# Gated cross-attention block, end of the kernel: norms of the last two tiles one by one, and the last tile's final step in two column halves stored by two queues

## The chip, the cores and the metric

The kernel runs on one core of one Trainium2 chip. The metric is the device time of one execution in microseconds (us); lower is better.

## The reference

The inputs are x (4 batches of 512 rows and 512 columns, float32), a context of 4 x 512 x 256, two scalar gates and small weights. What is computed, batch by batch:

```
q, k   = ctx @ Wq.T + bq, ctx @ Wk.T + bk                  # 512 x 128
att    = softmax(q @ k.T, axis=-1)                         # 512 x 512
y      = x + tanh(g_xattn) * (layernorm(x) @ att.T)
out    = (layernorm(y) @ weight) * scale                   # the "ffn", 512 x 512
v      = max(norm of a row of out, 1e-7)
out    = out * tanh(v) / (v + 1e-7)
out    = out * min(0.99 / max(norm of that row, 1e-7), 1)
result = y + tanh(g_ffn) * out
```

For each row the last three steps boil down to one factor, min(tanh(v) / (v + 1e-7), 0.99 / v), times the gate. A row's norm must be known over all 512 columns before any of its columns can be finished.

## The kernel before

Each batch b (0 to 3) has four tiles l (0 to 3) of 128 rows by 512 columns. All work on a tile has rows on the 128 partitions. Each engine's order of work over all tiles is written out by hand, one call per line; the engines meet only at counting semaphores. With a batch's attention done, a tile goes through these steps:

- `attend` (TensorE, into `pv_ps`), `add_attention` (VectorE, L707, into `y_rows`), `stats_y` and `moments_y` (VectorE), `rstd_y` and `norm_z` (GpSimd), `z_hi` (ScalarE) and `z_lo` (VectorE), which cut the float32 value into two float16 parts.
- `turn_z`: SyncE (SP) issues the transposing DMA.
- `ffn` (TensorE): 12 matmuls of 128x128 by 128x512 (`split_product`, L993 to L995) into one of three banks `ffn_ps`. The tile number n = 4b + l picks the bank, and `ffn` waits for `final` of tile n - 3.
- `square` (ScalarE, L486): squares the bank and sums each row into `sq_sum`; the sum is written by a second instruction, ACTIVATION_READ_ACCUMULATOR.

The row factor is then worked out for two tiles at a time; h is 0 for tiles 0 and 1 of a batch, and 1 for tiles 2 and 3:

- `norm_o(b, h)` (GpSimd, L323): waits for `square` of both tiles, and raises the two columns of `sq_sum` to the power 0.5.
- `clamp_v` (VectorE, L725 and L726), `tanh_o` (ScalarE, L491), `invert_v` (VectorE, L731 and L733), `factor_o` (VectorE, L742, and L747 once for each tile, into `f_all`).
- `final(b, l)` (VectorE, L753): one instruction over 128x512 for each tile, which reads `ffn_ps`, `f_all` and `y_rows` and writes `y_rows`.
- `store(b, l)` (SP, L170): waits for `final` of the tile and issues one DMA of 256 KB, 128 rows of 2 KB, to the output.

The lists end like this. TensorE: `ffn(3,0)`, `ffn(3,1)`, `ffn(3,2)`, `ffn(3,3)`. ScalarE: `square(3,1)`, `tanh_o(3,0)`, `square(3,2)`, `square(3,3)`, `tanh_o(3,1)`. GpSimd: `norm_o(3,0)`, `norm_o(3,1)`. VectorE: factor for tiles 0 and 1, `final(3,0)`, `final(3,1)`, factor for tiles 2 and 3, `final(3,2)`, `final(3,3)`. SP: the four stores of batch 3, then a wait for every store of the kernel (L259). ScalarE issues DMAs only at the very start (weights, biases and gates, L507 to L512).

Of the kernel before, what the change touches and what calls it, by code (L numbers as in the profile page):

```python
# [10 lines left out]
ALU = mybir.AluOpType  # L11
ACT = mybir.ActivationFunctionType
# [14 lines left out]
def gated_block(nc, x, ctx, g_xattn, g_ffn, wq, bq, wk, bk, w, scale, out):  # L27
    P = 128
    B, S, N = x.shape
    C = ctx.shape[2]  # L30
    D = wq.shape[0]
    T = S // P
    CT = C // P
    assert (B, T, CT, D, N, S) == (4, 4, 2, P, T * P, T * P)
    LAST = B - 1

    with ExitStack() as stack:  # L37
# [64 lines left out]
        def qk_bank(b, i):  # L102
            return (ffn_ps[0], ffn_ps[2])[i] if b == 1 else (front_ps[2], front_ps[0])[i]

        def energy_bank(b, m):
            return (front_ps[1], front_ps[2], front_ps[0], ffn_ps[1] if b < 2 else front_ps[1])[m]

# [28 lines left out]
        @block.sync  # L136
        def _(sp):
            def load_ctx(b):
                sp.dma_start(ctx_rows[:, b, :, :], ctx[b].rearrange("(t p) c -> p t c", p=P)).then_inc(ctx_in[b], 16)

            def load_x(b, l):
                sp.dma_start(x_rows[:, b, l, :], x[b, l * P:(l + 1) * P, :]).then_inc(x_in[b][l], 16)

            def load_weights():
                sp.dma_start(ws_rows[:, :, :], w.rearrange("(t p) n -> p t n", p=P)).then_inc(w_in, 16)
                sp.dma_start(scale_all[:, :], scale.rearrange("(a n) -> a n", a=1).to_broadcast([P, N])).then_inc(scale_in, 16)

            def turn_x(b, l):
                sp.wait_ge(x_lo_done, T * b + l + 1)
                if b > 1:  # L150
                    sp.wait_ge(pv_done, T * (b - 2) + l + 1)
                sp.dma_start_transpose(xt[b % 2][:, l, :, :], x_parts[:, l, :, :].rearrange("p h n -> p (h n)"))\
                  .then_inc(xt_in[l], 16)

            def turn_p(b, m):
                sp.wait_ge(p_lo_done, T * b + m + 1)
                if b > 1:
                    sp.wait_ge(pv_done, T * (b - 1))
                sp.dma_start_transpose(pt[b % 2][:, :, m * P:(m + 1) * P], p_parts[:, m, :, :].rearrange("p h n -> p (h n)"))\
                  .then_inc(pt_in[m], 16)  # L160

            def turn_z(b, l):
                sp.wait_ge(z_lo_done, T * b + l + 1)
                if b > 0:
                    sp.wait_ge(ffn_done, T * (b - 1) + l + 1)
                sp.dma_start_transpose(zt[:, l, :, :], z_parts[:, l, :, :].rearrange("p h n -> p (h n)")).then_inc(zt_in[l], 16)

            def store(b, l):
                sp.wait_ge(final_done, T * b + l + 1)
                sp.dma_start(out[b, l * P:(l + 1) * P, :], y_rows[b % 2][:, l, :]).then_inc(stored[b][l], 16)  # L170

            load_ctx(0)
            load_x(0, 0)
            load_x(0, 1)
            load_ctx(1)
            load_x(0, 2)
            load_weights()
            load_x(0, 3)
            turn_x(0, 0)
            turn_x(0, 1)  # L180
            load_x(1, 0)
            load_x(1, 1)
            load_x(1, 2)
            turn_p(0, 0)
            turn_p(0, 1)
            turn_p(0, 2)
            turn_p(0, 3)
            load_x(1, 3)
            load_ctx(2)
            turn_x(0, 2)  # L190
            load_x(2, 0)
            load_x(2, 1)
            turn_x(0, 3)
            load_x(2, 2)
            turn_z(0, 0)
            turn_p(1, 0)
            turn_z(0, 1)
            turn_p(1, 1)
            turn_p(1, 2)
            turn_p(1, 3)  # L200
            turn_x(1, 0)
            load_x(2, 3)
            turn_x(1, 1)
            load_x(3, 0)
            load_ctx(3)
            turn_x(1, 2)
            turn_x(1, 3)
            turn_p(2, 0)
            turn_z(0, 2)
            load_x(3, 1)  # L210
            turn_p(2, 1)
            turn_p(2, 2)
            turn_z(0, 3)
            turn_x(2, 0)
            turn_p(2, 3)
            load_x(3, 2)
            turn_x(2, 1)
            turn_x(2, 2)
            store(0, 0)
            load_x(3, 3)  # L220
            turn_z(1, 0)
            store(0, 1)
            turn_z(1, 1)
            turn_z(1, 2)
            store(0, 2)
            turn_x(2, 3)
            turn_z(1, 3)
            store(0, 3)
            turn_p(3, 0)
            store(1, 0)  # L230
            turn_p(3, 1)
            turn_z(2, 0)
            turn_z(2, 1)
            turn_p(3, 2)
            store(1, 1)
            turn_p(3, 3)
            turn_x(3, 0)
            turn_x(3, 1)
            store(1, 2)
            turn_x(3, 2)  # L240
            turn_z(2, 2)
            turn_x(3, 3)
            store(1, 3)
            turn_z(2, 3)
            turn_z(3, 0)
            turn_z(3, 1)
            store(2, 0)
            store(2, 1)
            turn_z(3, 2)
            store(2, 2)  # L250
            turn_z(3, 3)
            store(2, 3)
            store(3, 0)
            store(3, 1)
            store(3, 2)
            store(3, 3)
            for b in range(B):
                for l in range(T):
                    sp.wait_ge(stored[b][l], 16)  # L259

        @block.gpsimd
        def _(pool):
# [55 lines left out]
                                   ALU.add, ALU.mult).then_inc(zn_done, 1)  # L318

            def norm_o(b, h):  # L320
                c, n = slice(2 * h, 2 * h + 2), 2 * b + h + 1
                pool.wait_ge(sq_done, 2 * n)
                pool.tensor_tensor(norm[:, b, c], sq_sum[:, b, c], half[:, :], ALU.pow).then_inc(norm_done, 1)  # L323

            pool.memset(ident[:, :], 0.0).then_inc(ident_done, 1)
            pool.memset(half[:, :], 0.5).then_inc(consts_done, 1)
# [90 lines left out]
            norm_z(3, 3)  # L417
            norm_o(3, 0)
            norm_o(3, 1)

        @block.scalar
        def _(act):
# [64 lines left out]
                               accum_out=sq_sum[:, b, l:l + 1]).then_inc(sq_done, 1)  # L487

            def tanh_o(b, h):
                act.wait_ge(v_done, 2 * (2 * b + h) + 1)  # L490
                act.activation(v_tanh[:, b, 2 * h:2 * h + 2], v_pair[:, b, 0, 2 * h:2 * h + 2], ACT.Tanh).then_inc(v_tanh_done, 1)  # L491

            def weights_hi(j):
                act.wait_ge(w_factor_done, 1)
# [164 lines left out]
            square(3, 1)  # L659
            tanh_o(3, 0)  # L660
            square(3, 2)
            square(3, 3)
            tanh_o(3, 1)

        @block.vector
        def _(dve):
# [35 lines left out]
            def add_attention(b, l):  # L702
                n = T * b + l
                dve.wait_ge(pv_done, n + 1)
                if b > 1:
                    dve.wait_ge(stored[b - 2][l], 16)
                dve.scalar_tensor_tensor(out=y_rows[b % 2][:, l, :], in0=pv_ps[n % 2][:, :], scalar=y_gate[:, 0:1],  # L707
                                         in1=x_rows[:, b, l, :], op0=ALU.mult, op1=ALU.add).then_inc(y_done, 1)
# [11 lines left out]
                dve.tensor_tensor(z_parts[:, l, 1, :], zn[:, l % 2, :], z_parts[:, l, 0, :], ALU.subtract).then_inc(z_lo_done, 1)  # L720

            def clamp_v(b, h):
                c, n = slice(2 * h, 2 * h + 2), 2 * b + h + 1
                dve.wait_ge(norm_done, n)
                dve.tensor_scalar(v_pair[:, b, 0, c], norm[:, b, c], NORM_EPS, None, ALU.max).then_inc(v_done, 1)  # L725
                dve.tensor_scalar(v_pair[:, b, 1, c], norm[:, b, c], NORM_EPS, NORM_EPS, ALU.max, ALU.add).then_inc(v_done, 1)  # L726

            def invert_v(b, h):
                c, n = slice(2 * h, 2 * h + 2), 2 * b + h + 1
                dve.wait_ge(v_done, 2 * n)  # L730
                dve.reciprocal(v_inv[:, b, :, c], v_pair[:, b, :, c]).then_inc(v_inv_done, 1)  # L731
                dve.wait_ge(v_inv_done, n)
                dve.tensor_scalar(f_clip[:, b, c], v_inv[:, b, 0, c], MAX_NORM, None, ALU.mult).then_inc(f_clip_done, 1)  # L733
# [2 lines left out]


            def factor_o(b, h):
                c, n = slice(2 * h, 2 * h + 2), 2 * b + h + 1
                dve.wait_ge(v_inv_done, n)  # L740
                dve.wait_ge(v_tanh_done, n)
                dve.tensor_tensor(f_exp[:, b, c], v_tanh[:, b, c], v_inv[:, b, 1, c], ALU.mult).then_inc(f_exp_done, 1)  # L742
                dve.wait_ge(f_clip_done, n)
                dve.wait_ge(f_exp_done, n)
                dve.wait_ge(f_gate_done, 1)
                for l in (2 * h, 2 * h + 1):
                    dve.tensor_scalar(f_all[:, b, l:l + 1], f_exp[:, b, l:l + 1], f_clip[:, b, l:l + 1], f_gate[:, 0:1],  # L747
                                      ALU.min, ALU.mult).then_inc(f_done, 1)

            def final(b, l):  # L750
                n = T * b + l
                dve.wait_ge(f_done, n + 1)
                dve.scalar_tensor_tensor(out=y_rows[b % 2][:, l, :], in0=ffn_ps[n % 3][:, :], scalar=f_all[:, b, l:l + 1],  # L753
                                         in1=y_rows[b % 2][:, l, :], op0=ALU.mult, op1=ALU.add).then_inc(final_done, 1)

            def weights_max():
                dve.wait_ge(ws_done, T)
# [227 lines left out]
            invert_v(3, 1)  # L985
            factor_o(3, 1)
            final(3, 2)
            final(3, 3)

        @block.tensor  # L990
        def _(pe):
# [180 lines left out]
```

## Time and profile before

| what | value |
|---|---|
| time, median of 3 runs | 140.59 us (140.58 to 140.81) |
| time of the profiled execution | 140.98 us |
| its span, first to last instruction | 138.9 us |
| TensorE busy | 122.3 us, 88% of the span |
| VectorE, ScalarE, GpSimd busy | 105.1, 84.2, 78.5 us |
| mean granted TensorE clock | 0.987 of full speed |
| store of a tile, issue to landing, median of 16 | 2.4 us |

The span is measured between the first and the last instruction of the program; the device time holds some 2.1 us more (140.98 less 138.9). The table is read as follows: TensorE is busy most of the time, so the body of the kernel runs at its pace; what stands after its last matmul is a tail in which it is idle, and that tail has to be read from the trace instruction by instruction.

### The profile page before, as it was taken

The page shows a single profiled execution, that of the slowest core. Times are in us where ns is not written, and L with a number is a line of the kernel's source. Part 1 is how long each engine was busy: PE and PEld are TensorE (multiplying, and loading weights), DVE is VectorE, ACT ScalarE, POOL GpSimd, SP SyncE. Part 2 cuts the span into 40 slices and gives each one's busy share as a digit, 9 for nine tenths or more (in the row PEclk, how much of TensorE's full clock was granted, in tenths as well). Part 3 has the DMA queues.
Part 4 walks back from the last instruction along what each step waited for, and adds up shares of the span by engine and source line. Part 5 has one row for each costly group of instructions (what it writes and reads, how often), then busy time and mean ns, then how long its engine had stood idle before and what let it go on. Part 6 is the DMA issues. An engine that isn't in the chain of part 4 may idle for free. (4 is left out here: it accounts for less than half of the span.)

```text
span 138.9 us, 2040 instructions
## 1 busy us (share of the span) xinstructions
PE 122.3 (88%) x547; PEld 62.5 (45%) x547; DVE 105.1 (76%) x239; ACT 84.2 (61%) x208; POOL 78.5 (57%) x148
## 2 busy tenths in 40 slices
PE   6789799959999998899997999999979999997900
PEld 2448584624556463465543544444334444442300
DVE  0174998699999997699968799698965696774442
ACT  0536399778999989588538489649208206242220
POOL 2045929762789245969999177962693544642020
PEclk9999999999999999999999999999999999999995
DMA  4979875999609999989499854689997942819404
GB/s 93 315 263 376 159 230 109 177 250 220 138 29 187 187 183 302 167 164 235 85 170 258 255 110 121 129 217 185 213 194 187 225 94 56 221 50 256 172 0 151
DMA packets 58954, 24.77 MB, mean 178 GB/s; under 512 B 51904, under 2 KB 54208, under 8 KB 58944
## 3 DMA queue, kind: packets, MB, share of 16 engines
q1 hardware_dynamic: 58080, 24.39, 75.9%
q10 hardware_dynamic: 864, 0.26, 1.1%
q8 instruction: 4, 0.07, 0.2%
q14 instruction: 6, 0.05, 0.1%
HBM read 7.87 MB, written 4.19 MB: 87 GB/s over the span
## 5 line engine op out<-in xcount | busy, mean ns | idle before, releaser
L993 PE MATMUL ffn_ps<-w_hi,zt 128*128 128x512 f16 x64 | 24.3, 379 | 2.0 <-DVE y_rows L753 0.9
L993 PE MATMUL pv_ps<-pt,xt 128*128 128x512 f16 x64 | 24.3, 380 | 1.7 <-DMA xt<-x_parts 1.6
L994 PE MATMUL pv_ps<-pt,xt 128*128 128x512 f16 x64 | 24.3, 379 | 0.0
L995 PE MATMUL pv_ps<-pt,xt 128*128 128x512 f16 x64 | 24.3, 379 | 0.0
L995 PE MATMUL ffn_ps<-w_lo,zt 128*128 128x512 f16 x64 | 24.2, 379 | 0.0
L994 PE MATMUL ffn_ps<-w_hi,zt 128*128 128x512 f16 x64 | 24.2, 379 | 0.0
L479 ACT ACTIVATE z_parts<-zn 128x512 f16<-128x512 f32 x16 | 10.0, 626 | 12.4 <-POOL zn L317 12.4
L293 POOL TENSOR_SCALAR xn<-x_rows,x_nm,x_rstd 128x512 f32<-128x512 f32 x16 | 15.0, 937 | 3.3 <-DVE x_parts L700 2.9
L473 ACT ACTIVATE x_parts<-xn 128x512 f16<-128x512 f32 x16 | 10.0, 623 | 11.0 <-POOL xn L293 10.9
L317 POOL TENSOR_SCALAR zn<-y_rows,y_nm,y_rstd 128x512 f32<-128x512 f32 x16 | 15.5, 969 | 1.9 <-issue 1.5
L486 ACT ACTIVATE squares<-ffn_ps,f_unit 128x512 bf16<-128x512 f32 x16 | 10.8, 677 | 6.8 <-PE ffn_ps L995 6.7
L700 DVE TENSOR_TENSOR x_parts<-xn,x_parts 128x512 f16<-128x512 f32 x16 | 10.9, 682 | 4.8 <-ACT x_parts L473 4.8
L323 POOL TENSOR_TENSOR norm<-sq_sum,half 128x2 f32<-128x2 f32 x8 | 5.6, 697 | 15.2 <-ACT squares L486 15.2
L720 DVE TENSOR_TENSOR z_parts<-zn,z_parts 128x512 f16<-128x512 f32 x16 | 11.0, 687 | 3.7 <-ACT z_parts L479 3.6
L707 DVE SCALAR_TENSOR_TENSOR y_rows<-pv_ps,y_gate,x_rows 128x512 f32<-128x512 f32 x16 | 11.9, 742 | 2.4 <-PE pv_ps L995 2.3
L687 DVE SCALAR_TENSOR_TENSOR p_parts<-probs,p_factor,p_parts 128x512 f16<-128x512 f32 x16 | 12.2, 771 | 0.4 <-ACT p_parts L452 0.4
L441 ACT ACTIVATE probs<-front_ps,neg_max 128x512 f32<-128x512 f32 x14 | 9.4, 675 | 4.7 <-DVE neg_max L679 4.7
L305 POOL TENSOR_SCALAR y_ve<-y_mv 128x1 f32<-128x1 f32 x16 | 4.8, 300 | 13.0 <-DVE y_mv L716 12.3
L993 PEld LDWEIGHTS ffn_ps<-w_hi,zt 128*128 128x128 f16 x64 | 6.2, 97 | 12.2 <-issue 3.6
L753 DVE SCALAR_TENSOR_TENSOR y_rows<-ffn_ps,f_all,y_rows 128x512 f32<-128x512 f32 x16 | 11.7, 740 | 0.0
L452 ACT ACTIVATE p_parts<-probs,p_factor 128x512 f16<-128x512 f32 x16 | 11.3, 714 | 0.1
L712 DVE BATCH_NORM_STATS2 y_bn<-y_rows 128x6 f32<-128x512 f32 x16 | 11.0, 690 | 0.2
(108 smaller groups left out, 249.4 us busy)
## 6 DMA issues: line engine op xcount, KB each, us to landing
x_rows<-in_x SPq DMA_DIRECT2D x16, 256.0 KB, 3.4
out<-y_rows SPq DMA_DIRECT2D x16, 256.0 KB, 2.4
ctx_rows<-in_ctx SPq DMA_DIRECT2D x4, 512.0 KB, 5.4
ws_rows<-in_L_ffn_weight SPq DMA_DIRECT2D x1, 1024.0 KB, 10.0
scale_all<-in_L_ffn_scale SPq DMA_DIRECT2D x1, 256.0 KB, 10.1
xt<-x_parts SPq DMA_TRANSPOSE x16, 3.3
pt<-p_parts SPq DMA_TRANSPOSE x16, 3.3
zt<-z_parts SPq DMA_TRANSPOSE x16, 3.2
```

The lines of the kernel that those rows point to most:

```text
L293: pool.tensor_scalar(xn[:, l % 2, :], x_rows[:, b, l, :], x_nm[:, b, l:l + 1], x_rstd[:, b, l:l + 1], ALU.add, ALU.mult).then_inc(xn_done, 1)
L317: pool.tensor_scalar(zn[:, l % 2, :], y_rows[b % 2][:, l, :], y_nm[:, b, l:l + 1], y_rstd[:, b, l:l + 1], ALU.add, ALU.mult).then_inc(zn_d ...
L452: act.activation(p_parts[:, m, 0, :], probs[:, m, :], ACT.Copy, scale=p_factor[:, b, m:m + 1]).then_inc(p_hi_done, 1)
L687: dve.scalar_tensor_tensor(out=p_parts[:, m, 1, :], in0=probs[:, m, :], scalar=p_factor[:, b, m:m + 1], in1=p_parts[:, m, 0, :], op0=ALU.m ...
L700: dve.tensor_tensor(x_parts[:, l, 1, :], xn[:, l % 2, :], x_parts[:, l, 0, :], ALU.subtract).then_inc(x_lo_done, 1)
L707: dve.scalar_tensor_tensor(out=y_rows[b % 2][:, l, :], in0=pv_ps[n % 2][:, :], scalar=y_gate[:, 0:1], in1=x_rows[:, b, l, :], op0=ALU.mult ...
L712: dve.bn_stats(y_bn[:, b, l, :], y_rows[b % 2][:, l, :]).then_inc(y_bn_done, 1)
L720: dve.tensor_tensor(z_parts[:, l, 1, :], zn[:, l % 2, :], z_parts[:, l, 0, :], ALU.subtract).then_inc(z_lo_done, 1)
L753: dve.scalar_tensor_tensor(out=y_rows[b % 2][:, l, :], in0=ffn_ps[n % 3][:, :], scalar=f_all[:, b, l:l + 1], in1=y_rows[b % 2][:, l, :], o ...
L993: pe.matmul(dst, lhs_hi, rhs_hi, start=start, stop=False)
L994: pe.matmul(dst, lhs_lo, rhs_hi, start=False, stop=False)
L995: return pe.matmul(dst, lhs_hi, rhs_lo, start=False, stop=stop)
```

## The change

Four edits, and one wait:

- `norm_group(b, h)` gives the columns of a group and its number. For batches 0 to 2 the groups stay pairs of tiles. In batch 3 they are tiles 0 and 1 together, tile 2 alone, and tile 3 alone. `norm_o`, `clamp_v`, `tanh_o`, `invert_v` and `factor_o` take their columns from it, and the lists get the third group. ScalarE runs `tanh_o(3,1)` between `square(3,2)` and `square(3,3)`.
- `final(3,3)` becomes `final_half(3,3,0)` and `final_half(3,3,1)`, of 128x256 each.
- The store of the last tile becomes two DMAs of 128 rows of 1 KB: the first half is issued by ScalarE after the first half of the final step, the second by SP after the second.
- SP waits for 32 instead of 16 on the last tile's store semaphore.
- `add_attention(0,0)` waits for `y_gate` as well.

```diff
+        def norm_group(b, h):
+            first, after = ((0, 2), (2, 3), (3, 4))[h] if b == LAST else (2 * h, 2 * h + 2)
+            return slice(first, after), 2 * b + h + 1
@@ SP
+            def store_second_half(b, l):
+                sp.wait_ge(final_done, T * b + l + 2)
+                sp.dma_start(out[b, l * P:(l + 1) * P, N // 2:N], y_rows[b % 2][:, l, N // 2:N]).then_inc(stored[b][l], 16)
-            store(3, 3)
+            store_second_half(3, 3)
-                    sp.wait_ge(stored[b][l], 16)
+                    sp.wait_ge(stored[b][l], 32 if (b, l) == (LAST, T - 1) else 16)
@@ GpSimd
             def norm_o(b, h):
-                c, n = slice(2 * h, 2 * h + 2), 2 * b + h + 1
-                pool.wait_ge(sq_done, 2 * n)
-                pool.tensor_tensor(norm[:, b, c], sq_sum[:, b, c], half[:, :], ALU.pow).then_inc(norm_done, 1)
+                c, n = norm_group(b, h)
+                pool.wait_ge(sq_done, T * b + c.stop)
+                pool.tensor_tensor(norm[:, b, c], sq_sum[:, b, c], half[:, 0:c.stop - c.start], ALU.pow).then_inc(norm_done, 1)
             norm_o(3, 0)
             norm_o(3, 1)
+            norm_o(3, 2)
@@ ScalarE
+            def store_first_half(b, l):
+                act.wait_ge(final_done, T * b + l + 1)
+                act.dma_start(out[b, l * P:(l + 1) * P, 0:N // 2], y_rows[b % 2][:, l, 0:N // 2]).then_inc(stored[b][l], 16)
             square(3, 2)
+            tanh_o(3, 1)
             square(3, 3)
-            tanh_o(3, 1)
+            tanh_o(3, 2)
+            store_first_half(3, 3)
@@ VectorE
             def add_attention(b, l):
+                if n == 0:
+                    dve.wait_ge(y_gate_done, 1)
+            def final_half(b, l, h):
+                n, c = T * b + l, slice(h * N // 2, (h + 1) * N // 2)
+                dve.wait_ge(f_done, n + 1)
+                dve.scalar_tensor_tensor(out=y_rows[b % 2][:, l, c], in0=ffn_ps[n % 3][:, c], scalar=f_all[:, b, l:l + 1],
+                                         in1=y_rows[b % 2][:, l, c], op0=ALU.mult, op1=ALU.add).then_inc(final_done, 1)
             final(3, 2)
-            final(3, 3)
+            clamp_v(3, 2)
+            invert_v(3, 2)
+            factor_o(3, 2)
+            final_half(3, 3, 0)
+            final_half(3, 3, 1)
```

`clamp_v`, `tanh_o`, `invert_v` and `factor_o` change in the same way as `norm_o`: their columns and their number come from `norm_group`.

## Rows read from the trace of the kernel before

**Rows 1.** Timeline, TensorE, the last matmul: start, duration (us), engine, line, tiles.
```profile
131.72 0.38 PE L995 MATMUL ffn_ps<-w_lo,zt 128*128 128x512 f16 x1
```

**Rows 2.** Timeline, ScalarE, end of the kernel; in brackets the idle time before.
```profile
129.85 0.19 ACT L486 ACTIVATION_READ_ACCUMULATOR squares<-ffn_ps,f_unit 128x1 f32 x1
132.14 0.69 ACT L486 ACTIVATE squares<-ffn_ps,f_unit 128x512 bf16<-128x512 f32 x1 [2.09 <-PE ffn_ps L995]
132.72 0.19 ACT L486 ACTIVATION_READ_ACCUMULATOR squares<-ffn_ps,f_unit 128x1 f32 x1
133.92 0.20 ACT L491 ACTIVATE v_tanh<-v_pair 128x2 f32<-128x2 f32 x1 [1.01 <-DVE v_pair L725]
```

**Rows 3.** Timeline, GpSimd, end of the kernel.
```profile
132.99 0.69 POOL L323 TENSOR_TENSOR norm<-sq_sum,half 128x2 f32<-128x2 f32 x1 [5.76 <-ACT squares L486]
```

**Rows 4.** Timeline, VectorE, end of the kernel.
```profile
133.72 0.17 DVE L725 TENSOR_SCALAR v_pair<-norm 128x2 f32<-128x2 f32 x1 [3.86 <-POOL norm L323]
...
134.28 0.16 DVE L742 TENSOR_TENSOR f_exp<-v_tanh,v_inv 128x2 f32<-128x2 f32 x1
134.54 0.46 DVE L747 TENSOR_SCALAR f_all<-f_exp,f_clip,f_gate 128x1 f32<-128x1 f32 x2
134.91 1.40 DVE L753 SCALAR_TENSOR_TENSOR y_rows<-ffn_ps,f_all,y_rows 128x512 f32<-128x512 f32 x2
```

**Rows 5.** Timeline, SP's DMA issues: three of the last four stores.
```profile
129.23 0.33 SPq L170 DMA_DIRECT2D out<-y_rows  x1
...
135.68 0.33 SPq L170 DMA_DIRECT2D out<-y_rows  x1
...
136.34 0.33 SPq L170 DMA_DIRECT2D out<-y_rows  x1
```

**Rows 6.** DMA issues around 136.34: size of each, us from issue to landing.
```profile
out<-y_rows SPq DMA_DIRECT2D x1, 256.0 KB, 2.0
```

**Rows 7.** Instructions of the program's end (L37): ns min/median/max, first and last start.
```profile
L37 SPq COMPARE_BRANCH  x1: 41/41/41, 138.5 to 138.5; - x1
```

**Rows 8.** Groups by line and form: busy us, mean ns; idle before. GpSimd powers of one column.
```profile
L282 POOL TENSOR_TENSOR x_rstd<-x_ve,minus_half 128x1 f32<-128x1 f32 x16 | 10.0, 623 | 1.0
L309 POOL TENSOR_TENSOR y_rstd<-y_ve,minus_half 128x1 f32<-128x1 f32 x16 | 8.7, 546 | 0.0
```

**Rows 9.** Groups by line and form, VectorE: one tile's factor, and one operation in three widths.
```profile
L679 DVE TENSOR_REDUCE neg_max<-front_ps 128x1 f32<-128x512 f32 x14 | 9.3, 683 | 1.3 <-PE front_ps L995 1.3
...
L747 DVE TENSOR_SCALAR f_all<-f_exp,f_clip,f_gate 128x1 f32<-128x1 f32 x16 | 3.6, 269 | 0.8
...
L758 DVE TENSOR_REDUCE w_max<-ws_rows 128x1 f32<-128x2048 f32 x1 | 2.3, 2286 | 1.2 <-POOL ws_rows L300 1.2
...
L766 DVE TENSOR_REDUCE w_max_all<-ffn_ps 128x1 f32<-128x128 f32 x1 | 0.3, 281 | 0.0
```

**Rows 10.** Windows: busy us of each engine, granted clock, DMA share, GB/s.
```profile
130.00:130.10 0.10, 0.10 (x2) 0.09 (x1) 0.00 (x0) 0.04 (x1) 0.00 (x0) 1.00 0.38 143
...
136.50:137.00 0.50, 0.00 (x0) 0.00 (x0) 0.00 (x0) 0.00 (x0) 0.00 (x0) 0.50 0.97 365
137.75:138.00 0.25, 0.00 (x0) 0.00 (x0) 0.00 (x0) 0.00 (x0) 0.00 (x0) 0.50 0.59 213
```

**Rows 11.** Windows at the start of the kernel, where DMAs carry rows of 1 KB.
```profile
1.70:2.30 0.60, 0.60 (x3) 0.18 (x2) 0.00 (x0) 0.00 (x0) 0.00 (x0) 1.00 1.29 154
...
3.00:3.60 0.60, 0.60 (x3) 0.16 (x2) 0.00 (x0) 0.00 (x0) 0.00 (x0) 1.00 1.00 338
```

**Rows 12.** Instructions on the tile y_gate: ns min/median/max, first and last start (us).
```profile
L707 DVE SCALAR_TENSOR_TENSOR y_rows<-pv_ps,y_gate,x_rows x16: 732/742/752, 32.8 to 120.4; 128x512 f32<-128x512 f32 x16
L505 ACT ACTIVATE y_gate<-tanh_gates x1: 203/203/203, 26.1 to 26.1; 128x1 f32<-128x1 f32 x1
```

**Rows 13.** DMA issues at the start: landing of ScalarE's two 128 KB loads, us.
```profile
wqk_rows<-in_L_xattn_Wq ACTq DMA_DIRECT2D x1, 128.0 KB, 3.0
wqk_rows<-in_L_xattn_Wk ACTq DMA_DIRECT2D x1, 128.0 KB, 4.4
```

More of the change, by code:

```diff
@@ L489, in tanh_o @@
             def tanh_o(b, h):
-                act.wait_ge(v_done, 2 * (2 * b + h) + 1)
-                act.activation(v_tanh[:, b, 2 * h:2 * h + 2], v_pair[:, b, 0, 2 * h:2 * h + 2], ACT.Tanh).then_inc(v_tanh_done, 1)
+                c, n = norm_group(b, h)
+                act.wait_ge(v_done, 2 * n - 1)
+                act.activation(v_tanh[:, b, c], v_pair[:, b, 0, c], ACT.Tanh).then_inc(v_tanh_done, 1)
+            def store_first_half(b, l):
+                act.wait_ge(final_done, T * b + l + 1)
+                act.dma_start(out[b, l * P:(l + 1) * P, 0:N // 2], y_rows[b % 2][:, l, 0:N // 2]).then_inc(stored[b][l], 16)
             def weights_hi(j):
@@ L722, in clamp_v @@
             def clamp_v(b, h):
-                c, n = slice(2 * h, 2 * h + 2), 2 * b + h + 1
+                c, n = norm_group(b, h)
                 dve.wait_ge(norm_done, n)
@@ L728, in invert_v @@
             def invert_v(b, h):
-                c, n = slice(2 * h, 2 * h + 2), 2 * b + h + 1
+                c, n = norm_group(b, h)
                 dve.wait_ge(v_done, 2 * n)
@@ L738, in factor_o @@
             def factor_o(b, h):
-                c, n = slice(2 * h, 2 * h + 2), 2 * b + h + 1
+                c, n = norm_group(b, h)
                 dve.wait_ge(v_inv_done, n)
@@ L745, in factor_o @@
                 dve.wait_ge(f_gate_done, 1)
-                for l in (2 * h, 2 * h + 1):
+                for l in range(c.start, c.stop):
                     dve.tensor_scalar(f_all[:, b, l:l + 1], f_exp[:, b, l:l + 1], f_clip[:, b, l:l + 1], f_gate[:, 0:1],
```

## The prediction

> **What bounds the kernel now.** The page's busy times come first: TensorE is busy 88% of the span, so the body goes at its pace. The diff touches nothing that TensorE waits for, so the place to read is the end. The chain of waits gives the order there, and the timelines of the single engines give the times; the reader is to see a relay in which one engine works and the others wait.
>
> The last matmul starts at 131.72 [rows 1]. ScalarE squares the bank from 132.14 and has the row sums at 132.72 + 0.19 = 132.91 [rows 2]. GpSimd takes the root of two columns from 132.99 to 133.68 [rows 3]; it had waited 5.76 us, since both sums must be there, although tile 2's was ready at 129.85 + 0.19 = 130.04 [rows 2]. VectorE's small steps run from 133.72, the two factors from 134.54, the two finals from 134.91 to 136.31 [rows 4]. SP issues the store of tile 2 at 135.68 and that of tile 3 at 136.34 [rows 5]. The last store lands 2.0 us after its issue, at 138.34 [rows 6], and the program's end follows at 138.5 [rows 7], 0.4 us before the end of the span. So from the last matmul 7.2 us pass in which every piece of the relay is on the path, and a piece made shorter shortens the time one for one, until something else is late.
>
> **The change part by part.**
>
> *The root of one column.* GpSimd's power of one column takes 0.546 us in one place and 0.623 in another [rows 8], against 0.69 for two [rows 3]. The bounds are a saving of 0.07 and of 0.14, none at all if the root differed from both. I take 0.14: the row of 0.546 stands in the same stretch, where nothing else runs beside it. VectorE then begins at 133.58 instead of 133.72.
>
> *The small steps.* `clamp_v`, `tanh_o`, `invert_v` and the product take as long for one column as for two: the whole stretch from 133.72 to 134.54 is made of instructions of 0.16 to 0.2 us [rows 2, 4], which is a fixed price. I take no saving; the bounds are 0 and 0.05. There is one factor instead of two: the final started 134.91 - 134.54 = 0.37 after the first factor [rows 4]; now it starts after one of 0.27 [rows 9] and a hand-over of 0.02 (an estimate: the last final's end at 136.31 and the issue that waited for it at 136.34 lie 0.03 apart, [rows 4, 5]), so 0.29. That saves 0.08, with 0 and 0.1 as bounds.
>
> *The finals.* Tile 2's final leaves the path. Before, two finals took 1.40 us [rows 4], each 0.74 and the second 0.66 after the first. Now there are two halves. No row shows this operation at 256 columns. The reduction in three widths gives the slope: (2286 - 683) / 1536 = 1.044 ns a column, and (683 - 281) / 384 = 1.047 [rows 9]. So a half takes 0.74 - 256 x 1.045 ns = 0.475 us, and the second starts 0.66 - 0.267 = 0.39 after the first. Together 0.87 instead of 1.40: 0.53 saved. The bounds are 0.6 saved (half of 0.74 each and the overlap) and none (each half as dear as a whole). I take 0.53, the slope being the same between both pairs of widths.
>
> Up to here: 0.14 + 0.08 + 0.53 = 0.75. The second half is finished at 136.31 - 0.75 = 135.56 and the first at 135.56 - 0.39 = 135.17.
>
> *Tile 2 by itself.* Its steps fit in the gap. Sum at 130.04, root of 0.55 until about 130.7, then 0.8 for the small steps, factor and final: the final ends near 132.5, and VectorE is needed next at 133.58. On ScalarE, `tanh_o(3,1)` is now ahead of `square(3,3)`, which is on the path. It would run near 130.9 for 0.2 us, and the square starts only at 132.14 after 2.09 us idle [rows 2]: 1.0 us of cover. Without it the wait would cost what the tanh is late, one for one. Behind `final(3,2)` nothing but the last tile is queued on VectorE. Store of tile 2 is issued near 132.5 instead of 135.68 and has landed by 134.6, before the last tile's data starts. It was not free before: its 256 KB at 365 GB/s [rows 10] are 0.72 us of all 16 engines, and it started only 0.66 before the last store, so the last one's data began just as it ended.
>
> *The stores.* A store has three parts. From issue to first data: the store of 129.23 [rows 5] moves from about 130.06, since the window 130.00 to 130.10 is 0.38 busy [rows 10], so 0.83 us. Data: 0.72 for 256 KB. From last data to landing: the last data moves at about 137.75 + 0.25 x 0.59 = 137.90 [rows 10], landing is at 138.34, so 0.44. The sum, 1.99, answers to the 2.0 [rows 6]. For a half the first and last part stay, and the data is 131 KB in packets of 1 KB. The nearest row with such packets and the engines full runs at 338 GB/s [rows 11], so 0.39 us; the other row of that size, ScalarE's first load, runs at 154 GB/s [rows 11], which would make 0.85. I take 0.39, since the slow row is the first transfer of the program, with little queued behind it. So a half lands 0.83 + 0.39 + 0.44 = 1.66 after its issue. First half: issued by ScalarE at 135.19, data 136.02 to 136.41. Second: issued by SP at 135.58, data 136.41 to 136.80, landing at 137.24. The two transfers just don't overlap; the engines' total of 0.78 us from 136.02 gives the same end. 138.34 - 137.24 = 1.10, that is 0.76 from the earlier issue and 0.34 from the shorter transfer. The bounds for the second term are 0.36 gained (half of 0.72) and 0.36 lost (both halves at 0.72).
>
> The Trainium skill speaks against the two queues: "DMA: Bandwidth & Descriptors", section "Issuing engines are not separate DMA queues", says that DMAs from ScalarE, SyncE and GpSimd end on the same 16 engines and that another issuing engine saves only the time of the issue. No run shows that yet for stores. By the rule alone the sum would lose its 0.34; by the rows the gain isn't bandwidth but that the first half's bytes are gone when the second's start.
>
> *What costs nothing.* The added wait for `y_gate`: that tile is written at 26.1 + 0.2 us and first read at 32.8 [rows 12], so it is met 6.5 us early; one more semaphore wait on VectorE there costs a hand-over of some 0.03 us at most, in front of the first `add_attention`, far from the end. ScalarE's DMA issue has nothing behind it on that engine.
>
> **The sum.** Span 138.9 - 1.10 = 137.8; the profiled time would be 140.98 - 1.10 = 139.88. The profiled execution was 0.39 above the median of the runs, so the median becomes 140.59 - 1.10 = 139.49, and I say 139.5 us.
>
> **The rivals.**
>
> *A. The split itself brings nothing.* The last store takes 2.0 us whatever it carries: fixed parts and interleaving eat the 0.34. For it: the last store's 2.0 is already less than the 2.4 that is the median of the 16 stores, and no store of half the size has been seen. Against: its data part is plainly 0.72 long in the windows [rows 10]. The gain would be 0.76, the time 139.8. The rule of the Trainium skill given above points this way.
>
> *B. Packets cost by number, not by size.* 128 packets of 1 KB take the 0.72 that 128 of 2 KB take. Both halves then need 1.44 from 136.02, so 137.46 + 0.44 = 137.90, a gain of 0.44 and a time of 140.15. For it: 154 GB/s in the first row of [rows 11]. Against: 338 in the second.
>
> *C. ScalarE's queue is slow, and the time gets longer.* Its 128 KB loads landed 3.0 and 4.4 us after issue [rows 13]. If the first half landed as these did, it would be at 135.19 + 3.0 = 138.19 (gain 0.15, no change that can be told) or + 4.4 = 139.59 (1.25 longer, 141.8). It decides from a landing of 3.15 us on, since 135.19 + 3.15 = 138.34. Against: those were the first DMAs of the program, with several megabytes asked for beside them by SP, and at the end the engines are empty.
>
> *D. The change doesn't do what it says:* the last tile's final waits for something else than its own norm, for instance a late `tanh_o(3,1)` holding up `square(3,3)`. The cover of 1.0 us speaks against it. If it were used up, most of the 0.75 would stay; I give it no share of its own.
>
> **How the numbers follow.** Forecast 0.70, its own range 139.2 to 139.75. A 0.14. B 0.08. C 0.08, half of it no change and half slower. The range 139.1 to 140.2 takes in the forecast, A and B, and leaves C and the far ends of the bounds out. A measurement of this kernel tells about 0.2%, 0.28 us, from no change: faster needs 140.31 or less. Forecast, A and nearly all of B are faster: 0.91. Same 0.05, slower 0.04.
>
> **What would show it.** GpSimd's roots in batch 3: three instead of two, the last of about 0.55 us, right after the last accumulator read. `tanh_o(3,1)` done a microsecond before `square(3,3)`. TensorE unchanged until its last matmul. Two finals of 128x256 of about 0.475 us, 0.39 apart. SP's last issue 0.76 earlier against the last matmul, and its landing about 1.65 later; ScalarE's landing not after SP's. Landing of 2.0 for the half would be A, data of 1.4 us at the end B, SP waiting for ScalarE's half C. I am wrong altogether if the last matmul moves, or if SP's last wait ends later than 138.

## The result and the profile after

The changed kernel takes 139.62 us (median of 20 runs, 139.21 to 141.15) against 140.59 us before (20 runs, 140.06 to 142.53). The ratio is 0.9932, its 95% interval 0.9907 to 0.9956: faster by 0.7%, or 0.97 us. 139.5 was forecast, 1.09 us under the median before.

Two further timings, each beside the kernel before on the same chip, gave ratios of 0.9939 (0.9913 to 0.9966) and 0.9938 (0.9914 to 0.9961).

The two profiled spans, 138.9 and 137.1, differ by more: 1.8 us. So the first thing to do is to part the span at TensorE's last matmul, which stands ahead of all the edits at the end of the kernel. This is the end of the timeline of the kernel after (start, duration in us, engine, line, tiles, idle time before):

```profile
130.17 0.20 ACT L502 ACTIVATE v_tanh<-v_pair 128x1 f32<-128x1 f32 x1 [0.84 <-DVE v_pair L744]
...
131.00 0.38 PE L1025 MATMUL ffn_ps<-w_lo,zt 128*128 128x512 f16 x1
...
131.07 0.75 DVE L772 SCALAR_TENSOR_TENSOR y_rows<-ffn_ps,f_all,y_rows 128x512 f32<-128x512 f32 x1
...
131.41 0.69 ACT L496 ACTIVATE squares<-ffn_ps,f_unit 128x512 bf16<-128x512 f32 x1 [1.04 <-PE ffn_ps L1025]
132.00 0.19 ACT L496 ACTIVATION_READ_ACCUMULATOR squares<-ffn_ps,f_unit 128x1 f32 x1
132.27 0.55 POOL L332 TENSOR_TENSOR norm<-sq_sum,half 128x1 f32<-128x1 f32 x1 [2.32 <-ACT squares L496]
132.85 0.15 DVE L744 TENSOR_SCALAR v_pair<-norm 128x1 f32<-128x1 f32 x1 [1.03 <-POOL norm L332]
...
133.38 0.16 DVE L761 TENSOR_TENSOR f_exp<-v_tanh,v_inv 128x1 f32<-128x1 f32 x1
133.63 0.27 DVE L766 TENSOR_SCALAR f_all<-f_exp,f_clip,f_gate 128x1 f32<-128x1 f32 x1
133.94 0.88 DVE L779 SCALAR_TENSOR_TENSOR y_rows<-ffn_ps,f_all,y_rows 128x256 f32<-128x256 f32 x2
134.46 0.35 ACTq L506 DMA_DIRECT2D out<-y_rows  x1
134.84 0.33 SPq L179 DMA_DIRECT2D out<-y_rows  x1
```

The last two stores, from the DMA issues after 134.4 (size, us from issue to landing):

```profile
out<-y_rows ACTq DMA_DIRECT2D x1, 128.0 KB, 1.8
out<-y_rows SPq DMA_DIRECT2D x1, 128.0 KB, 1.7
```

SP's branch at the program's end (first and last start):

```profile
L37 SPq COMPARE_BRANCH  x1: 41/41/41, 136.7 to 136.7; - x1
```

Counted from the start of the last matmul (131.72 in [rows 1], 131.00 here), the relay of the two kernels reads:

| event, us after the start of the last matmul | before | forecast | after |
|---|---|---|---|
| row sums of tile 3 ready [rows 2] | 1.19 | 1.19 | 1.19 |
| root starts [rows 3] | 1.27 | 1.27 | 1.27 |
| first small step [rows 4] | 2.00 | 1.86 | 1.85 |
| factor starts [rows 4] | 2.82 | 2.68 | 2.63 |
| finals on the path start [rows 4] | 3.19 | 2.97 | 2.94 |
| last final ends [rows 4] | 4.59 | 3.84 | 3.82 |
| SP's last issue [rows 5] | 4.62 | 3.86 | 3.84 |
| last landing [rows 6] | 6.66 | 5.52 | 5.57 |
| end of the span | 7.14 | 6.04 | 6.06 |

The tail, from that matmul to the end of the span, went from 7.14 to 6.06 us, 1.09 less; 1.10 was forecast. The views print spans and landings to 0.1 us, which is too coarse here: a tail worked out from a printed span can be wrong by 0.05, and a difference of two by 0.1. The traces hold them to 0.001 us (spans of 138.863 and 137.054, last landings 2.035 and 1.722 after the issue), and the tails and landings in the table and below are worked out from these. The texts set down before the runs use tails from printed spans, 7.18 and 6.10. The gain of 1.09 is made of 0.774 from the earlier issue of the last store and 0.313 from its shorter landing. (The forecast's 5.52 starts from a landing of 2.0, that is from 6.62 before.)

The other 0.72 us lie ahead of the last matmul. Repeated profiles show below that this part changes from one execution to the next. That is also why the timings can't confirm the tail's 1.09 closely: the medians fell by 0.97, 0.73 and 0.84 us in the three comparisons, each less than 1.09, though all three intervals have room for it.

### The profile page after: what moved, and what is told of

It reads as the page before. It is cut to its first block and busy times, and to the rows that moved or that the text cites. A ratio compares the mean times of both kernels' runs of the same rounds, so it can differ in the third digit from the quotient of the medians.

```text
span 137.1 us, 2051 instructions
## 1 busy us (share of the span) xinstructions
PE 122.4 (89%) x546; PEld 62.7 (46%) x547; DVE 106.1 (77%) x245; ACT 84.4 (62%) x209; POOL 78.9 (58%) x149
## 5 line engine op out<-in xcount | busy, mean ns | idle before, releaser
L332 POOL TENSOR_TENSOR norm<-sq_sum,half 128x2 f32<-128x2 f32 (+1 forms) x9 | 6.0, 664 | 14.7 <-ACT squares L496 14.7
L772 DVE SCALAR_TENSOR_TENSOR y_rows<-ffn_ps,f_all,y_rows 128x512 f32<-128x512 f32 x15 | 11.0, 741 | 0.0
```

## The experiments

Every kernel below was profiled, and its tail read in the same way. In the runs marked "timed" it also ran in turns with the kernel before.

**1. Norms one by one, nothing halved** (timed).

```diff
-            store_second_half(3, 3)
+            store(3, 3)
-            store_first_half(3, 3)
-            final_half(3, 3, 0)
-            final_half(3, 3, 1)
+            final(3, 3)
```

> The norms of the last two tiles one by one, as in the change, but the last tile's final in one piece of 512 columns and its store as one DMA of SP. The tail is read from the start of the last matmul to the end of the span: 7.18 us before (131.72 to 138.9), 6.10 in the change (131.00 to 137.1). Theory of the prediction (the pieces add up): the final starts 2.94 after the last matmul as in the change, takes 0.74, is issued at +3.70, lands 2.0 later, and the end is 0.56 behind: a tail of 6.27, so 0.91 of the 1.08 gained come from the norms and only 0.17 from the halves. Time about 0.91 under before, 139.7. Rival (the halves carry the 0.53 and 0.34 that the prediction gave them): a tail of 6.10 + 0.53 + 0.34 = 6.97, time 140.4.

Last matmul at 131.60, span 137.8, tail 6.21. Ratio 0.9925 (0.9897 to 0.9954). SP's last wait goes back to 16 in this kernel. The timeline shows one final, from +2.95, and the DMA issues show that its store lands after 2.0:

```profile
134.55 0.75 DVE L771 SCALAR_TENSOR_TENSOR y_rows<-ffn_ps,f_all,y_rows 128x512 f32<-128x512 f32 x1
...
135.33 0.33 SPq L175 DMA_DIRECT2D out<-y_rows  x1
```

```profile
out<-y_rows SPq DMA_DIRECT2D x1, 256.0 KB, 2.0
```

So 0.93 of the 1.09 us come from the norms alone, as the theory had it (0.91), and the halves add 0.15. The rival's 6.97 is out. The 0.15 stand in the tails only, which repeat to 0.01 us. The timings don't show them: on the same chip the median was 139.81 (7 runs) here and 140.32 (10 runs) for the change, and the intervals of their ratios overlap.

**2. Halves and two queues, norms in pairs as before** (timed).

```diff
-            first, after = ((0, 2), (2, 3), (3, 4))[h] if b == LAST else (2 * h, 2 * h + 2)
-            return slice(first, after), 2 * b + h + 1
+            return slice(2 * h, 2 * h + 2), 2 * b + h + 1
...
-            tanh_o(3, 1)
             square(3, 3)
-            tanh_o(3, 2)
+            tanh_o(3, 1)
```

The third calls of `norm_o`, `clamp_v`, `invert_v` and `factor_o` go as well.

> The last tile's final in two halves and the two stores on two queues, but the norms of the last two tiles together as before. Theory: tile 2's final and its 256 KB store stay just ahead. The second half ends 0.13 later than before (two instructions instead of one), and the DMA engines have 0.72 + 0.78 us of data from tile 2's start on, so the last data comes at +6.30 against the last matmul, and the tail is 6.30 + 0.44 + 0.56 = 7.3, against 7.18 before: no gain, about 0.1 lost, time 140.6 to 140.7. Rival (a half store is worth its 0.34 whatever stands before it): a tail of 7.18 + 0.13 - 0.34 = 6.97, time 140.4.

Last matmul at 131.46, span 138.7, tail 7.22, so 0.08 longer than before, where 0.1 was expected. Ratio 1.0022 (0.9992 to 1.0052), no difference that timing can tell. On the timeline of VectorE tile 2's final still stands in front, and the windows at the end (the last two columns are the DMA share and GB/s) show the DMA engines full until 137.75, that is +6.29, where 6.30 was expected:

```profile
134.66 0.74 DVE L770 SCALAR_TENSOR_TENSOR y_rows<-ffn_ps,f_all,y_rows 128x512 f32<-128x512 f32 x1
135.31 0.87 DVE L777 SCALAR_TENSOR_TENSOR y_rows<-ffn_ps,f_all,y_rows 128x256 f32<-128x256 f32 x2
```

```profile
137.50:137.70 0.20, 0.00 (x0) 0.00 (x0) 0.00 (x0) 0.00 (x0) 0.00 (x0) 0.50 0.97 343
137.70:137.80 0.10, 0.00 (x0) 0.00 (x0) 0.00 (x0) 0.00 (x0) 0.00 (x0) 0.50 0.46 144
```

The halves by themselves bring nothing: the DMA engines are then kept busy from tile 2's store on, and packets of 1 KB take a little longer than packets of 2 KB. The two edits of the change aren't two gains that add up; the second has its gain only when the first has cleared the way.

**3. Both halves from one queue** (timed).

```diff
+                sp.dma_start(out[b, l * P:(l + 1) * P, 0:N // 2], y_rows[b % 2][:, l, 0:N // 2]).then_inc(stored[b][l], 16)
@@ SP
+            store_first_half(3, 3)
             store_second_half(3, 3)
@@ ScalarE
-            store_first_half(3, 3)
```

> The change, but both halves are issued by SP, one behind the other; ScalarE issues nothing at the end. Theory: SP is idle, its issue of the first half takes 0.33 and the second half is finished 0.38 after the first, so the second issue is not held up and the tail stays 6.10 within 0.05; the second queue is worth nothing. Rival (the second queue matters: the issue of the second half waits behind the first, or one queue works its packets in order): a tail longer by 0.1 to 0.35, and a landing of 1.8 to 2.0 instead of 1.7.

Last matmul at 131.65, span 137.8, tail 6.14. Ratio 0.9917 (0.9885 to 0.9950). The tail is 0.09 longer than the change's 6.06. The theory allowed 0.05 and the rival asked for 0.1 at least; the landing of the second half, 1.81 after its issue against 1.72 in the change, is what the rival named. SP's two issues of this kernel, and the windows in which the first half's data ends and the second's begins:

```profile
135.11 0.33 SPq L179 DMA_DIRECT2D out<-y_rows  x1
135.50 0.42 SPq L183 DMA_DIRECT2D out<-y_rows  x1
```

```profile
136.20:136.30 0.10, 0.00 (x0) 0.00 (x0) 0.00 (x0) 0.00 (x0) 0.00 (x0) 0.50 0.98 328
136.30:136.40 0.10, 0.00 (x0) 0.00 (x0) 0.00 (x0) 0.00 (x0) 0.00 (x0) 0.50 0.51 154
136.40:136.50 0.10, 0.00 (x0) 0.00 (x0) 0.00 (x0) 0.00 (x0) 0.00 (x0) 0.50 0.58 195
136.50:136.60 0.10, 0.00 (x0) 0.00 (x0) 0.00 (x0) 0.00 (x0) 0.00 (x0) 0.50 0.95 328
...
136.80:136.90 0.10, 0.00 (x0) 0.00 (x0) 0.00 (x0) 0.00 (x0) 0.00 (x0) 0.50 0.37 113
```

The same stretch of the change, with two queues, has no such dip:

```profile
135.30:135.40 0.10, 0.00 (x0) 0.00 (x0) 0.00 (x0) 0.00 (x0) 0.00 (x0) 1.00 0.52 184
...
135.70:135.80 0.10, 0.00 (x0) 0.00 (x0) 0.00 (x0) 0.00 (x0) 0.00 (x0) 1.00 1.01 328
...
136.10:136.20 0.10, 0.00 (x0) 0.00 (x0) 0.00 (x0) 0.00 (x0) 0.00 (x0) 1.00 0.31 93
```

The second issue isn't held up (it starts 0.39 after the first, as the second half is finished 0.38 to 0.39 after the first), but it takes 0.42 instead of 0.33, and its data comes about 0.1 later, behind two windows at half load. The last data has moved at 136.84, +5.19, and in the change at 136.13, +5.13. By these shares the second queue is worth about 0.06 us, by landing and tail 0.09, the same 0.09 by which the second issue is longer. "Worth nothing" was wrong by that much, and timing can't see it. This agrees with the rule of the Trainium skill that was weighed in the prediction ("DMA: Bandwidth & Descriptors", "Issuing engines are not separate DMA queues").

**4. Halves of the final, one whole store** (profile only).

```diff
-                sp.dma_start(out[b, l * P:(l + 1) * P, N // 2:N], y_rows[b % 2][:, l, N // 2:N]).then_inc(stored[b][l], 16)
+                sp.dma_start(out[b, l * P:(l + 1) * P, :], y_rows[b % 2][:, l, :]).then_inc(stored[b][l], 16)
-            store_first_half(3, 3)
```

> The change with the last final still in two halves on VectorE, but one store of 256 KB issued by SP after the second half. Theory (a transfer's length counts at the end): the issue comes 3.84 after the last matmul as in the change, lands 2.0 later instead of 1.7, so the tail is 6.10 + 0.3 = 6.4, longer than the 6.20 of the kernel with norms alone, whose final in one piece ended 0.14 earlier. Rival A of the prediction (a store's landing does not depend on its size): 6.10.

SP's last wait is for 16 again. Last matmul at 131.15, span 137.5, tail 6.34. SP's issue is at 135.00, so at +3.85 as in the change, and the landing takes 2.0 instead of 1.7. With the norms done one by one, the halves cost 0.13 on VectorE (6.34 against 6.21 of experiment 1) and win 0.28 in the transfer (6.34 against 6.06). Rival A of the prediction, a landing that does not depend on the size, falls.

**5. Tile 2's tanh behind the last square** (profile only).

```diff
-            tanh_o(3, 1)
             square(3, 3)
+            tanh_o(3, 1)
             tanh_o(3, 2)
```

> The change with tanh_o(3,1) put back behind square(3,3) on ScalarE, all else kept. Theory: tile 2's tanh then runs at +1.2 against the last matmul instead of at -0.83, its final from about +2.0 instead of +0.07, and the last tile's small steps, in VectorE's order behind it, start at about +2.7 instead of +1.85: a tail of 6.9, most of the gain lost. Rival (VectorE has room for tile 2's final anywhere in the gap): 6.10.

Last matmul at 131.91, span 138.7, tail 6.81. VectorE now waits 1.81 us for the tanh of tile 2, and tile 3's first small step, ready at +1.85 in the change, starts only when tile 2's final lets it, at 134.53, which is +2.62:

```profile
133.00 0.19 ACT L502 ACTIVATE v_tanh<-v_pair 128x1 f32<-128x1 f32 x1
...
133.29 0.16 DVE L761 TENSOR_TENSOR f_exp<-v_tanh,v_inv 128x1 f32<-128x1 f32 x1 [1.81 <-ACT v_tanh L502]
...
133.86 0.75 DVE L772 SCALAR_TENSOR_TENSOR y_rows<-ffn_ps,f_all,y_rows 128x512 f32<-128x512 f32 x1
134.53 0.14 DVE L744 TENSOR_SCALAR v_pair<-norm 128x1 f32<-128x1 f32 x1
```

0.75 of the 1.09 us are gone by one line in ScalarE's order. The tanh was expected at +1.2 and ran at +1.09, as it followed the accumulator read without a gap, so the tail is 0.1 shorter than the 6.9 expected. What the gain rests on is that all of tile 2's work fits into the time in which VectorE and ScalarE wait for tile 3.

**6. Without the wait for y_gate** (profile only).

```diff
-                if n == 0:
-                    dve.wait_ge(y_gate_done, 1)
```

> The change without the wait for y_gate in add_attention(0,0); the tile y_gate is then read with no wait of its own. Theory: nothing moves; the first add_attention starts as long after its last matmul as in the change and in the kernel before (within 0.05 us), and the tail is 6.10. Rival (the wait costs or moves something in the body): that distance differs by 0.1 us or more between the kernels with the wait and those without.

Last matmul at 131.60, span 137.7, tail 6.05. The last matmul of `attend(0,0)` and the first `add_attention` start at 32.19 and 32.79 before, at 31.82 and 32.43 in the change, and here, on the timeline, at:

```profile
31.85 0.38 PE L1023 MATMUL pv_ps<-pt,xt 128*128 128x512 f16 x1
...
32.45 0.73 DVE L724 SCALAR_TENSOR_TENSOR y_rows<-pv_ps,y_gate,x_rows 128x512 f32<-128x512 f32 x1
```

That is 0.60, 0.61 and 0.60 us: the wait costs nothing.

**7. The change again, twice** (timed).

> The change as it is, again, on the same chip as the three others. Theory: the tail from the last matmul is 6.10 again, while the moment of the last matmul (131.72 before, 131.00 in the first profile of the change) moves between executions by several tenths of a us with nothing in the code behind it. Rival: the last matmul is again 0.7 us earlier than in the kernel before, so the change (its wait for y_gate, or the loading of its code) moves the body too.

> The change again beside short_relay_2 on the same chip. Theory: tail 6.10, last matmul anywhere between 131.0 and 132.2, and the time 0.2 us above short_relay_2, which the spread of runs may hide. Rival: no order between the two, the tails differing by less than 0.1.

Both tails are 6.06. The last matmul started at 132.13 and 132.10, later than in the kernel before (131.72). Ratios 0.9939 (0.9913 to 0.9966) and 0.9938 (0.9914 to 0.9961). The rival, that the change makes the body 0.7 us shorter, falls. A smaller effect on the body is not ruled out, since the kernel before has one profile only. (In the third comparison the time was to lie 0.2 us above that of the kernel of experiment 9; it was 0.34.) Where the body differs can be read from VectorE's first use of x, `stats_x` of the first two tiles, which waits for the loads. Before, then the first profile of the change, then the second:

```profile
6.24 0.69 DVE L692 BATCH_NORM_STATS2 x_bn<-x_rows 128x6 f32<-128x512 f32 x1 [5.12 <-DMA x_rows<-in_x]
7.71 0.69 DVE L692 BATCH_NORM_STATS2 x_bn<-x_rows 128x6 f32<-128x512 f32 x1 [0.77 <-DMA x_rows<-in_x]
```

```profile
6.59 1.46 DVE L709 BATCH_NORM_STATS2 x_bn<-x_rows 128x6 f32<-128x512 f32 x2 [5.48 <-DMA x_rows<-in_x]
```

In the second profile of the change the pair starts at 6.93. The second of the two begins at 7.71, about 7.35 and about 7.65, when the load of the second tile lands. The first `add_attention` is 0.36 earlier in the first profile of the change than before (32.43 against 32.79), and in the second 0.49 later (33.28); part of that arises between the two events. The second step lies between 54 and 60 us, at the `add_attention` that waits for `attend(1,1)`:

```profile
58.98 0.75 DVE L707 SCALAR_TENSOR_TENSOR y_rows<-pv_ps,y_gate,x_rows 128x512 f32<-128x512 f32 x1 [1.31 <-PE pv_ps L995]
```

```profile
58.23 0.75 DVE L726 SCALAR_TENSOR_TENSOR y_rows<-pv_ps,y_gate,x_rows 128x512 f32<-128x512 f32 x1 [0.92 <-PE pv_ps L1025]
```

From 0.36 the lead has grown to 0.75 us. Both steps are far ahead of the edits at the end. Over all twelve profiles of this study the last matmul starts between 131.00 and 132.13, and both ends of that range are profiles of the change itself, whose three tails are 6.057, 6.060 and 6.059. The spans of its 20 timed executions in the main comparison go from 137.0 to 139.0.

The early loads alone don't decide it. In the third profile of the change the second tile's load came earliest of all,

```profile
7.30 0.69 DVE L709 BATCH_NORM_STATS2 x_bn<-x_rows 128x6 f32<-128x512 f32 x1 [0.21 <-DMA x_rows<-in_x]
```

and the last matmul still came at 132.10. Nor does TensorE's clock: in all twelve profiles the granted clock is 1.00 of full speed up to 134 us, and the lower means of the span come from the idle end, where it is 0.51 to 0.78 (134 to 140 us). Which transfers or waits make the body differ from one execution to the next stays open.

**8. A shorter factor for the last tile** (timed). This kernel leaves out the 1e-7 that is added to v in the last tile's factor. If each piece of the relay counts one for one, a piece taken out of VectorE's small steps must show in full.

```diff
             def clamp_v(b, h):
...
                 dve.tensor_scalar(v_pair[:, b, 0, c], norm[:, b, c], NORM_EPS, None, ALU.max).then_inc(v_done, 1)
+                if h == 2:
+                    return
...
             def invert_v(b, h):
...
+                if h == 2:
+                    dve.wait_ge(v_done, 2 * n - 1)
+                    dve.reciprocal(v_inv[:, b, 0, c], v_pair[:, b, 0, c]).then_inc(v_inv_done, 1)
+                    dve.wait_ge(f_gate_done, 1)
+                    dve.wait_ge(v_inv_done, n)
+                    dve.tensor_scalar(f_clip[:, b, c], v_inv[:, b, 0, c], f_gate[:, 0:1], None, ALU.mult).then_inc(f_clip_done, 1)
+                    return
...
             def factor_o(b, h):
...
+                if h == 2:
+                    dve.wait_ge(f_clip_done, n)
+                    dve.wait_ge(v_tanh_done, n)
+                    dve.tensor_scalar(f_all[:, b, c], v_tanh[:, b, c], MAX_NORM, f_clip[:, b, c], ALU.min, ALU.mult).then_inc(f_done, 1)
+                    return
```

> The change with the last tile's factor made by fewer steps in a row: the clamped norm v alone (its second form v + 1e-7 is left out, so the factor is min(tanh(v), 0.99) / v), its reciprocal, times the gate, and then one instruction of minimum and product after the tanh. Theory (each piece of the relay counts one for one): the reciprocal starts 0.08 earlier and one step of some 0.2 goes, the final starts at +2.68 instead of +2.94, the tail is 5.84 and the time 0.26 under the change, some 0.9% under the kernel before. Rival (the tanh on ScalarE, +2.04 to +2.24, is what the factor really waits for, or the end is set by the DMA engines): less than 0.1 gained.

Last matmul at 131.46, span 137.4, tail 5.92. Ratio 0.9927 (0.9892 to 0.9962). The final starts at +2.80 instead of +2.94: 0.14 gained where 0.26 were expected, and the tail is shorter by the same 0.14. The rival's reason does not hold: the tanh ended at +2.24, 0.32 before the last step. The steps on VectorE's timeline:

```profile
133.50 0.16 DVE L753 RECIPROCAL v_inv<-v_pair 128x1 f32<-128x1 f32 x1
133.77 0.21 DVE L756 TENSOR_SCALAR f_clip<-v_inv,f_gate 128x1 f32<-128x1 f32 x1
134.02 0.21 DVE L771 TENSOR_SCALAR f_all<-v_tanh,f_clip 128x1 f32<-128x1 f32 x1
```

What was missed is that the product with the gate takes 0.21, not 0.15 like the step in its place, and that it starts 0.11 after the reciprocal's end. It has two waits in front, the first of which had long been met. The last step has two waits as well, and starts only 0.04 after the product's end. The difference is in which of the two stands second. The trace has the wait written second as an instruction of its own, EVENT_SEMAPHORE (ns of one, then its start):

```profile
L755 DVEq EVENT_SEMAPHORE  x1: 21/21/21, 133.7 to 133.7; - x1
```

```profile
L770 DVEq EVENT_SEMAPHORE  x1: 21/21/21, 133.8 to 133.8; - x1
```

L755 waits for the reciprocal, so it comes after the reciprocal's end (133.66) and ahead of the product, on the path. L770 waits for the tanh, which was done, and runs while the product is still at work.

**9. The same with one wait less** (timed).

```diff
-                    dve.wait_ge(f_gate_done, 1)
                     dve.wait_ge(v_inv_done, n)
```

> The shorter factor of short_relay without its second wait ahead of the product with the gate (f_gate has been waited for by the first group of batch 3, earlier on the same engine). Theory: in short_relay 0.11 us lay between the end of the reciprocal (+2.20) and that product (+2.31), where a step with one wait follows within 0.03; so this step starts 0.08 earlier, the final at +2.72, and the tail is 5.86. Rival (the tanh's end at +2.24 sets the last step): the step before gains 0.08, the final stays at +2.80, the tail 5.94.

Last matmul at 131.96, span 137.8, tail 5.85. Ratio 0.9913 (0.9888 to 0.9939); the median is 139.89 (139.46 to 140.04, 6 runs) beside 140.23 (139.99 to 140.37, 7 runs) of the change on the same chip. On the timeline of VectorE the steps now follow one another like this:

```profile
134.00 0.16 DVE L753 RECIPROCAL v_inv<-v_pair 128x1 f32<-128x1 f32 x1
134.20 0.21 DVE L755 TENSOR_SCALAR f_clip<-v_inv,f_gate 128x1 f32<-128x1 f32 x1
134.45 0.21 DVE L770 TENSOR_SCALAR f_all<-v_tanh,f_clip 128x1 f32<-128x1 f32 x1
134.70 0.88 DVE L792 SCALAR_TENSOR_TENSOR y_rows<-ffn_ps,f_all,y_rows 128x256 f32<-128x256 f32 x2
```

The product starts 0.04 after the reciprocal's end instead of 0.11, the final at +2.74. The tail is 0.21 shorter than the change's, and the final starts 0.21 earlier. By tail this is the shortest of all the kernels here. By median it is 0.34 under the change on the same chip, but the intervals of the two ratios overlap, so timing doesn't settle their order. No run only swapped the two waits of experiment 8. The change's own factor has the same pattern, with the wait for `f_exp` not written first: it starts 0.09 after `f_exp` is ready (133.38 + 0.16 to 133.63). Writing that wait first may save some 0.05 us, an estimate from the 0.04 of the last step in experiment 8; it wasn't tried.

## Why the prediction was right, and where its steps were not

The forecast of 139.5 stands against 139.62 measured, and the sum of the tail, 1.10, against 1.09. The tail is where the mechanism is tested, and it agrees to 0.01. That the median came as near as 0.12 is in part luck: the executions of the change alone spread over 1.9 us, and in the two further comparisons the median fell by 0.73 and 0.84. Point by point:

- *What bounds the end.* Right. The tail is a relay in which a piece counts one for one; experiments 5, 8 and 9 move the tail by what they move the final's start, to within 0.01.
- *The root of one column.* 0.55 us, as in the row of the same stretch in [rows 8]. 0.14 forecast and measured.
- *The small steps.* 0.78 instead of 0.82 us; no saving was forecast, the bound was 0.05. Four hundredths, from VectorE's operations of one column (0.15 against 0.17 for the first).
- *One factor.* 0.06 of the 0.08: from the factor's start to the final's 0.31, not 0.29, since the hand-over took 0.04 and not 0.02.
- *The finals.* 0.88 for the two halves, where 0.87 came from the slope of the reduction in [rows 9].
- *Tile 2 by itself.* Its tanh ran at -0.83 and was done 1.04 us before the last square, as forecast, and its final from +0.07. Experiment 5 shows what the cover is worth: 0.75 us.
- *The stores.* 1.72 us for the half, 1.66 forecast, so the shorter landing brought 0.31 of its 0.34. Data moved from 135.35 to 136.13, 0.78 us for both halves at about 338 GB/s, the rate of the row with packets of 1 KB in [rows 11]. Rival B had 1.44, rival C a landing of 3.0 for ScalarE's half, which came after 1.8.
- *The wait for y_gate.* Nothing, as forecast.

The step that failed is the attribution. The prediction says that tile 2's final leaves the path, but it books that together with the two halves as one saving of 0.53, and puts 0.34 beside it under the shorter transfer. Of the 1.40 us of finals in [rows 4], 0.66 went because tile 2's final left the path, which the norms alone do; cutting the last final in two gives 0.13 of it back. The halves' net worth in the sum was thus 0.34 - 0.13 = 0.21. Experiment 1 shows 0.15, and experiment 4 its two parts, 0.28 won and 0.13 paid. The total did not suffer, but a reader who took from it that the halves carry four fifths of the gain would have kept the wrong half of the change: alone they gave 1.0022. The same slip stands in the sentences on the Trainium skill's rule, where two queues and two transfers were treated as one thing, so that the rule seemed to cost 0.34. Experiment 3 parts them: two transfers from one queue give nearly everything, the second queue 0.09. For rival A, which priced the split's failure at 139.8, the fair comparison would have been a whole final and a whole store: 0.14, 0.08 and 0.66, that is 0.88 under before. Experiment 1 measured 0.93.

One of the prediction's own signs pointed the wrong way: it called itself wrong if the last matmul moved. It moved by 0.72 us, but so it does from one execution of the same kernel to the next.

## What to carry to other kernels

In a tail that is a relay, first ask what of it belongs to another tile: work that is shared for cheapness (two tiles' norms in one instruction) makes the early tile wait for the late one, and then puts the early tile's large operation and transfer in front of the late one's. Take that apart before splitting the last piece; splitting pays only once nothing else is queued ahead of it, and each extra instruction gives a part back. And compare two profiles from a fixed event, such as the last matmul: here the moment of the last matmul moved by 1.1 us between executions of one kernel, as much as the change was worth, and the distance from it to the end by less than 0.01 us. Such a distance has to be worked out from times that are fine enough: with spans printed to 0.1 us the halves seemed to be worth 0.10, and they are worth 0.15.

## What the runs showed of the hardware

- Two DMA issues in a row on SP's queue: the second took 0.42 us instead of 0.33 and landed 1.81 instead of 1.72 after its start, and between the two transfers the DMA engines are half busy for about 0.2 us, which two queues don't show (experiment 3).
- A store of 128 KB landed 1.7 us after its issue and one of 256 KB 2.0 us after, with no other transfer in the way (experiments 1 and 4); packets of 1 KB moved at 338 to 343 GB/s with the engines full [rows 11, experiment 2], packets of 2 KB at 365 [rows 10].
- A VectorE step behind one semaphore wait started 0.03 or 0.04 us after the end of the step that releases it. With two waits it started 0.11 after when the wait just released was the second, and 0.04 after when it was the first (experiment 8).
